# Graph attention over 8192 nodes: the order of transfers and of the first passes rearranged

### What does this kernel compute?

```python
h = maximum(layernorm(x), 0)                     # x: 8192 x 128 f32
Wh = h @ W                                       # W: 128 x 128
s1, s2 = Wh @ a[:128, 0], Wh @ a[128:, 0]        # a: 256 x 1
e = leaky_relu(s1[:, None] + s2[None, :], 0.2)   # 8192 x 8192
masked = where(adj > 0, e, -9e15)                # adj: 8192 x 8192 int32
out = x + elu(softmax(masked, axis=1) @ Wh)
```

### What was edited?

Unit 0 is loaded in 16 transfers of 128 KiB, counted by a semaphore of their own, with all of SyncE's ahead of the rows of chunk 3; ScalarE orders its second group of them behind the first deviations. `a` comes as one row and is turned to columns by two small matmuls. ScalarE orders units 2 to 4 later, in single groups in part, and calls one exponential ahead of the source factors, so that the table is loaded there. On VectorE z stands ahead of the second half of the gates, `take_products(1)` within the first half steps, and the statistics and seeds of chunk 3 later. TensorE warms with 6 matmuls in place of 16, starts the first chunk with the first group of `wh`, and turns chunk 2 in the second half of chunk 0.

```diff
--- before.py
+++ after.py
@@ -80,7 +80,7 @@
         hbuf = big[:, 6 * BAND:7 * BAND]
         ebuf = big[:, 7 * BAND:8 * BAND]
         s2_all = big
-
+        a_row = weights[0:1, 0, 0:2 * F]
 
         xn = [hbuf.rearrange("p (t f) -> p t f", f=F), obuf[:, :].rearrange("p (t f) -> p t f", f=F)]
         ht = ebuf.rearrange("p (s c) -> p s c", s=2)
@@ -93,6 +93,7 @@
         wext = sb("wext", [P, FE])
         wt = sb("wt", [P, P])
         a21 = sb("a21", [P, 2])
+        spare = sb("spare", [P, 1])
         stats = sb("stats", [P, NT, 6])
         mean = sb("mean", [P, NT])
         scale = sb("scale", [P, NT])
@@ -143,13 +144,15 @@
         w_in, a_in = sem("w_in"), sem("a_in")
         x_in = [sem(f"x_in{k}") for k in range(CHUNKS)]
         raw_in = [sem(f"raw_in{k}") for k in range(RAW_SLOTS)]
+        unit0_in = sem("unit0_in")
+        UNIT0_PIECES = 4 * QUAD
         r_stored, r_in = sem("r_stored"), sem("r_in")
         out_done = sem("out_done")
 
         consts = sem("consts")
         dve_chain, pool_chain, stats_done = sem("dve_chain"), sem("pool_chain"), sem("stats_done")
-        wt_turned, wt_ready, wa_done, wa_ready = (
-            sem("wt_turned"), sem("wt_ready"), sem("wa_done"), sem("wa_ready"))
+        wt_turned, a_turned, wt_ready, wa_done, wa_ready = (
+            sem("wt_turned"), sem("a_turned"), sem("wt_ready"), sem("wa_done"), sem("wa_ready"))
         squares_ready, norms_done, bias_ready, flag_ready = (
             sem("squares_ready"), sem("norms_done"), sem("bias_ready"), sem("flag_ready"))
         var_ready, std_ready, bound_ready = sem("var_ready"), sem("std_ready"), sem("bound_ready")
@@ -208,6 +211,15 @@
                 eng.dma_start(raw[group * SQ:(group + 1) * SQ, slot, :, :].rearrange("p (b q) j -> p b q j", q=4),
                               rows.rearrange("x b k q j -> x b (k q) j")).then_inc(raw_in[slot], 16)
 
+        def load_first_unit(eng, group, parts):
+            for b in parts:
+                rows = adj_runs[0][:, b, 0, :, group * RUN:(group + 1) * RUN]
+                eng.dma_start(raw[group * SQ:(group + 1) * SQ, 0, b * 4:(b + 1) * 4, :], rows).then_inc(unit0_in, 16)
+
+        def landed(band, u):
+            slot = u % RAW_SLOTS
+            return band * (UNITS // RAW_SLOTS * 64) + (u // RAW_SLOTS + (1 if slot else 0)) * 64
+
         def store_band(eng, band, groups, signal):
             for group in groups:
                 part = slice(group * SQ, (group + 1) * SQ)
@@ -235,12 +247,14 @@
             sp.dma_start(wext[:, 0:F], w).then_inc(w_in, 16)
             for group in (0, 1):
                 load_x(sp, 0, group)
-            for k in range(2):
-                sp.dma_start(a21[:, 1 - k:2 - k], a[k * F:(k + 1) * F, :]).then_inc(a_in, 16)
+            sp.dma_start(a_row, a.rearrange("f o -> o f")).then_inc(a_in, 16)
             for k in range(1, EARLY + 1):
                 for group in (0, 1):
                     load_x(sp, k, group)
-            for u in range(RAW_SLOTS):
+            load_first_unit(sp, 0, range(QUAD))
+            load_first_unit(sp, 1, range(QUAD))
+            load_rows(ROWS_BEHIND[0], (0, 1))
+            for u in range(1, RAW_SLOTS):
                 load_unit(sp, 0, u, (0, 1))
                 if u in ROWS_BEHIND:
                     load_rows(ROWS_BEHIND[u], (0, 1))
@@ -278,7 +292,8 @@
             def general_path():
                 for k in range(EARLY + 1 + RAW_SLOTS // 2, CHUNKS):
                     load_rows(k, range(4))
-                for k in range(RAW_SLOTS):
+                sp.wait_ge(unit0_in, UNIT0_PIECES * 16)
+                for k in range(1, RAW_SLOTS):
                     sp.wait_ge(raw_in[k], 64)
                 with sp.Fori(0, BANDS) as k:
                     for t in range(TILES):
@@ -411,7 +426,7 @@
             for k in range(EARLY + 1):
                 for group in (2, 3):
                     load_x(act, k, group)
-            load_unit(act, 0, 0, (2, 3))
+            load_first_unit(act, 2, range(QUAD))
 
             def normalise(n, odd):
                 if odd == 0:
@@ -449,6 +464,7 @@
                 nc.scalar.activation(scale[:, part], var[:, :], ACT.Sqrt).then_inc(std_ready, 1)
 
             deviations(0)
+            load_first_unit(act, 3, range(QUAD))
             act.wait_ge(norms_done, 1)
             nc.scalar.activation(bound[:, :], ps[:, 1, 0:2], ACT.Sqrt, scale=float(F)).then_inc(bound_ready, 1)
             normalise(0, 0)
@@ -458,12 +474,11 @@
             deviations(1)
             relu(0)
             relu(1)
-            load_unit(act, 0, 2, (2, 3))
+            nc.scalar.activation(spare[:, :], identf[:, 0:1], ACT.Exp)
 
             def safe_path():
                 def form_gates(band, u):
-                    turn = u // RAW_SLOTS + 1
-                    act.wait_ge(raw_in[u % RAW_SLOTS], band * (UNITS // RAW_SLOTS * 64) + turn * 64)
+                    act.wait_ge(raw_in[u % RAW_SLOTS], landed(band, u))
                     if not isinstance(band, int) or band * UNITS + u >= GATE_SLOTS:
                         act.wait_ge(turned_ready, band * UNITS + (u - GATE_SLOTS + 1))
                     nc.scalar.activation(gate[:, u % GATE_SLOTS, :, :], raw[:, u % RAW_SLOTS, :, :], ACT.Sign)\
@@ -501,7 +516,7 @@
                     nc.scalar.activation(ebuf, hbuf, ACT.Exp).then_inc(exp_ready, 1)
 
                 def first_words():
-                    act.wait_ge(raw_in[0], 64)
+                    act.wait_ge(unit0_in, UNIT0_PIECES * 16)
                     nc.scalar.activation(gate[:, 0, :, 0:P], raw[:, 0, :, 0:P], ACT.Sign).then_inc(first_gates, 1)
                     act.wait_ge(first_gates, 1)
                     act.wait_ge(first_half, 1)
@@ -524,14 +539,22 @@
                     source_factors(0)
                     source_factors(1)
                     first_words()
-                    load_rows(2)
                     exp_rows(0)
                     relu(2)
                     relu(3)
-                    load_ahead(1)
+                    load_unit(act, 0, 2, (2, 3))
+                    load_rows(2)
+                    load_unit(act, 0, 3, (2,))
                     for u in range(1, UNITS):
+                        if u == 2:
+                            load_unit(act, 0, 4, (2,))
                         form_gates(0, u)
-                        if 2 <= u < UNITS - 1:
+                        if u == 1:
+                            load_unit(act, 0, 3, (3,))
+                        if u == 2:
+                            load_unit(act, 0, 4, (3,))
+                            load_rows(4)
+                        if 3 <= u < UNITS - 1:
                             load_ahead(u)
                         n = u // 2
                         if u == 1:
@@ -603,7 +626,8 @@
                 store_last(act, 1, (2, 3))
 
             def general_path():
-                load_unit(act, 0, 3, (2, 3))
+                for u in (2, 3):
+                    load_unit(act, 0, u, (2, 3))
                 for group in (2, 3):
                     load_x(act, 4, group)
                 for n in range(1, CHUNKS):
@@ -680,11 +704,13 @@
 
             dve.wait_ge(wt_turned, 1)
             nc.vector.tensor_copy(wt[:, :], ps[:, 4, 0:P]).then_inc(wt_ready, 1)
+            dve.wait_ge(a_turned, 1)
+            nc.vector.tensor_copy(a21[:, :], ps[:, 5, 0:2]).then_inc(wt_ready, 1)
             for part in range(2):
                 statistics(0, part)
             variances(0)
             dve.wait_ge(wa_done, 1)
-            link(nc.vector.tensor_copy(wext[:, F:FE], ps[:, 5, 0:2]))
+            link(nc.vector.tensor_copy(wext[:, F:FE], ps[:, 6, 0:2]))
             dve.sem_inc(wa_ready, 1)
 
             v = wext[:, F:FD]
@@ -757,7 +783,7 @@
                     return nc.vector.transpose(turned[:, chunk, :, half * UNIT:(half + 1) * UNIT], words)
 
                 def second_words():
-                    dve.wait_ge(raw_in[0], 64)
+                    dve.wait_ge(unit0_in, UNIT0_PIECES * 16)
                     words = slice(P, 2 * P)
                     nc.vector.tensor_scalar(gate[:, 0, :, words], raw[:, 0, :, words], 0, None, ALU.is_gt)\
                         .then_inc(first_half, 1)
@@ -850,14 +876,14 @@
                     for v in range(STEPS):
                         weigh_half(v)
                         if v == 1:
-                            statistics(3, 0)
-                        if v == 3:
-                            statistics(3, 1)
+                            take_products(1)
+                        if v in (3, 5):
+                            statistics(3, v // 2 - 1)
                     turn_ahead(1)
                     dve.wait_ge(turned_ready, 2)
                     for v in range(STEPS):
                         weigh_other_half(v)
-                        if v == 1:
+                        if v == STEPS - 1:
                             seeds(3)
                         if v in (2, 3):
```

(33 more changed lines are left out.)

### What did one profiled run look like?

One profiled execution on the slowest core, in us unless ns is written; L12 is line 12 of the kernel. 1 busy time (PEld: TensorE's weight loads), 2 busy tenths in 40 slices (PEclk: granted clock), 3 DMA queues, 4 the chain that ended last, 5 costly groups with the idle time before them and its releaser, 6 DMA issues.

```text
span 971.2 us, 20838 instructions
## 1 busy us (share of the span) xinstructions
PE 948.6 (98%) x8429; PEld 944.6 (97%) x8429; DVE 857.2 (88%) x911; ACT 525.1 (54%) x323; POOL 59.9 (6%) x140
## 2 busy tenths in 40 slices
PE   4899999999999999999999999999999999999997
PEld 3899999999999999999999999999999999999997
DVE  4999889899888988899888998889888998889985
ACT  3788654555455555465446545555544644556421
POOL 3764200000000000000000000000000000000000
PEclk9999999999999999999999999999999999999999
DMA  9999999999999999999999999999999999999900
GB/s 251 327 345 340 316 256 296 324 289 352 327 302 292 295 336 302 295 289 307 329 291 295 281 341 300 299 285 291 341 300 291 282 315 320 295 305 275 259 0 25
DMA packets 276947, 280.75 MB, mean 289 GB/s; under 512 B 9696, under 2 KB 272032, under 8 KB 276896
## 3 DMA queue, kind: packets, MB, share of 16 engines
q1 hardware_dynamic: 140272, 143.61, 53.4%
q10 hardware_dynamic: 136624, 136.50, 50.6%
HBM read 275.84 MB, written 4.23 MB: 288 GB/s over the span
## 4 chain that ended last, share of the span: by engine, by line
PE 94%; DVE 2%; DMA 1%; POOL 1%; SPq 1%; issue 0%; ACT 0%; DVEq 0%; POOLq 0%
PE ps L1110 81%; PE ps L1187 12%; DMA raw<-in_adj 1%; PE ps L1082 1%; PE ps L1072 0%; DVE weights L775 0%; POOL big L320 0%; SPq L199 0%; POOL big L319 0%; DVE wh L714 0%; DVE big L757 0%; SPq L208 0%; POOL root L344 0%; DVE stats L652 0%; POOL root L345 0%
## 5 line engine op out<-in xcount | busy, mean ns | idle before, releaser
L1110 PE MATMUL ps<-wh,weights 128*128 (+1 forms) x7040 | 789.3, 275 | 1.1 <-DVE weights L781 1.1
L1110 PEld LDWEIGHTS ps<-wh,weights 128*128 128x128 f32 x7040 | 787.7, 192 | 1.2 <-issue 1.2
L781 DVE SCALAR_TENSOR_TENSOR weights<-big,beta 128x1024 f32<-128x1024 f32 x504 | 632.8, 1275 | 90.9 <-PE ps L1110 78.1
L469 ACT ACTIVATE gate<-raw 128x4096 uint8<-128x4096 int32 x127 | 459.7, 3620 | 355.3 <-DVE big L757 315.3
L757 DVE STREAM_TRANSPOSE big<-gate 128x1024 int32<-128x1024 int32 x128 | 158.5, 1238 | 0.0
L1187 PE MATMUL ps<-wh,weights 128*128 (+1 forms) x1024 | 115.0, 275 | 0.0
L1187 PEld LDWEIGHTS ps<-wh,weights 128*128 128x128 f32 x1024 | 114.6, 192 | 0.2 <-DVE weights L781 0.2
L496 ACT ACTIVATE big<-ps,rden 128x128 f32<-128x128 f32 x56 | 15.3, 384 | 13.6 <-issue 13.6
L1133 PE MATMUL ps<-wh,weights 128*128 128x129 f32 x128 | 16.4, 279 | 2.4 <-DVE weights L775 1.5
L1133 PEld LDWEIGHTS ps<-wh,weights 128*128 128x128 f32 x128 | 15.1, 191 | 3.5 <-DVE weights L775 2.3
L596 ACT ACTIVATE big<-ps,last_rden 128x128 f32<-128x128 f32 x8 | 2.6, 367 | 28.4 <-DVE last_rden L917 28.3
(11 more groups left out here) (103 smaller groups left out, 159.5 us busy)
## 6 DMA issues: line engine op xcount, KB each, us to landing
raw<-in_adj ACTq DMA_DIRECT2D x256, 512.0 KB, 10.7
raw<-in_adj SPq DMA_DIRECT2D x256, 512.0 KB, 11.3
out_x<-obuf SPq DMA_DIRECT2D x28, 128.0 KB, 9.4
big<-r_rows SPq DMA_DIRECT2D x6, 512.0 KB, 15.6
xs<-in_x ACTq DMA_DIRECT2D x16, 128.0 KB, 9.9
xs<-in_x SPq DMA_DIRECT2D x16, 128.0 KB, 10.3
out_x<-obuf SPq DMA_DIRECT2D x6, 64.0 KB, 1.7
out_x<-obuf ACTq DMA_DIRECT2D x2, 64.0 KB, 2.5
```

Of the source, the lines that this page charges most:

```text
L469: nc.scalar.activation(gate[:, u % GATE_SLOTS, :, :], raw[:, u % RAW_SLOTS, :, :], ACT.Sign)\
L781: nc.vector.scalar_tensor_tensor(weights[:, v % WT_SLOTS, :], rbc[:, half, :], beta[:, bass.ds(jt, 1)], turned_bytes[:, chunk, v // QUAD, ...
L1110: ins = nc.tensor.matmul(acc[half][:, t // BANK_TILES, t % BANK_TILES, 0:FD], weights[:, u % WT_SLOTS, t * P:(t + 1) * P], moving, start=s ...
```

### What were the times without the change?

| | before |
|---|---|
| time, median of 3 runs | 973.78 us (971.77 to 973.97) |
| profiled execution, own time | 972.9 us |
| its span | 971.2 us |
| TensorE busy | 948.6 us (98%) |
| VectorE busy | 857.2 us (88%) |
| ScalarE busy | 525.1 us (54%) |
| DMA | 280.75 MB, 289 GB/s on average |

### What was predicted before the run?

TensorE was taken to bound the kernel from chunk 1's first full step; 0.8 us of slack plus 1.5 us from unit 3 landing sooner gave a 2.3 us gain, from 973.78 to 971.5 us, range 968.3 to 974.6.

### Faster or slower?

The edit cost 0.68% of the run time.

| | before | changed |
|---|---|---|
| time, median of 3 runs | 973.78 us | 980.04 us (978.57 to 980.05) |
| profiled execution, own time | 972.9 us | 978.57 us |
| its span | 971.2 us | 976.9 us |
| TensorE busy | 948.6 us | 951.1 us |
| first chunk-1 step on TensorE | 49.51 us | 49.81 us |

The changed kernel is slower: the ratio is 1.0068, with a 95% interval of 1.0050 to 1.0086. The forecast was 971.5 us, 2.3 us faster, with a range up to 974.6 us.

What follows compares the result with a forecast made beforehand.

Steps and rivals of the forecast that it cites:

- TensorE bounds the kernel from the first full step of chunk 1 onwards: TensorE is fully busy from 50 us to 900 us, so only idle time ahead of 49.5 us can be gained.
- VectorE's wait of 1.29 us for GpSimd goes too: At 38.27 us VectorE waits 1.29 us for GpSimd; later seeds were to remove this wait.
- Unit 0 lands at about 17 us: Unit 0's bytes, landing at 20.99 us before, come at about 17 us with units 1 and 2 held back.
- First weights some 4 us sooner: In the opening, unit 0, ScalarE's order and table load, z and the row of a together bring them some 4 us.
- counted zero for the low clock: Fewer warm-up matmuls may lengthen the low clock (0.83 between 20 and 30 us); VectorE's 0.70 us half steps set the pace.
- The gain is 0.8 + 1.5 = 2.3 us: At chunk 1's start: 0.81 us of slack behind unit 3's gates, plus unit 3 landing 1 to 2 us sooner than 42.37.
- The strongest way to the other side: ScalarE's orders split around the gates of units 1 and 2 land its half of unit 3 2 us later; chance slower 0.11.

Runs made afterwards that it cites:

- this opening alone: The changed kernel with VectorE's seeds and TensorE's transposes and products at their places of before: 974.93 us, ratio 1.0014 (0.9997 to 1.0032).

### Why was the prediction wrong?

The main cause: the change puts VectorE's seeds of chunks 3 and 4 five to six steps further on. VectorE makes a first guess of the reciprocal root for GpSimd, which refines it, and ScalarE needs the result to normalise the chunk's rows. Late seeds, late roots, and ScalarE stands in its program order ahead of the gates and the orders for later adjacency units: the gates of unit 6 began at 72.10 us in place of 64.69, and TensorE ran short of weights. With the seeds put back alone, the changed kernel took 974.95 us (1.0016 of the kernel before on the same chip, 1.0000 to 1.0033) in place of 980.04 (1.0068, 1.0050 to 1.0086); with the late seeds alone put into the kernel before, it took 981.53 us (1.0075, 1.0055 to 1.0096). With only chunk 3's seeds put back it took 977.35 us (1.0042, 1.0029 to 1.0056), so on these medians each of the two late calls carries about half; the intervals touch or overlap, so the split is rough.

Point by point:

- **TensorE bounds the kernel from the first full step of chunk 1 onwards, so the change can only earn idle time ahead of 49.5 us.** That holds for a gain, and I used it as if it held for a loss too. That TensorE was full from 50 us on says nothing of how much slack the engines that feed it had, and the change moved work there. In the changed kernel it executed 46 matmul instructions fewer between 50 and 100 us, about 5.1 us.
- **VectorE's wait of 1.29 us for GpSimd goes too, since those seeds come later.** This is the step that failed. The wait does go, but I booked it as a gain, put the cost of late seeds at nothing and never asked who waits for them. That cost is nearly the whole loss: 1.0068 with the seeds late, 1.0016 with them back. GpSimd stood idle for them 8.04 us ahead of the roots of chunk 3 and 8.26 us ahead of those of chunk 4 in the changed kernel. For chunk 4 the roots ended at 68.9 us and ScalarE waited 4.8 us for them. Before, they ended at 56.6 us and ScalarE took them at 61.61 us, so there had been 5.0 us of slack, and the seeds moved 11.6 us, from 49.28 to 60.87 us. For chunk 3 the seeds moved 6.3 us, from 38.27 to 44.56 us, and the slack was 2.4 us: the roots ended at 44.6 us and ScalarE took them at 47.01. ScalarE then waited 1.8 us, and the gates of unit 4 began at 52.94 us in place of 50.09. Rows of the kernel before (VectorE's seeds, GpSimd's last operation and ScalarE's normalise, all of chunk 4), then one of the changed kernel (ScalarE's normalise of chunk 3):

```profile
49.28 0.16 DVE L678 TENSOR_SCALAR seed<-late_var 128x8 int32<-128x8 int32 x1
...
56.33 0.23 POOL L348 TENSOR_SCALAR shift<-root 128x8 f32<-128x8 f32 x1
...
61.61 1.65 ACT L423 ACTIVATE big<-xs,shift,scale 128x128 f32<-128x128 f32 x4
```

```profile
49.84 1.27 ACT L438 ACTIVATE obuf<-xs,shift,scale 128x128 f32<-128x128 f32 x3 [1.82 <-POOLq L364]
```

- **Unit 0 lands at about 17 us.** It landed at 19.16 us, against 20.99 before. With the late seeds alone in the kernel before, whose opening is unchanged, it landed at 19.77 us, and in other kernels with the new opening at 19.1 to 20.7 us. So most of the 1.8 us can be the spread from one execution to the next.
- **First weights some 4 us sooner.** TensorE began its first half step at 23.88 us against 26.67, 2.8 us sooner; with the late seeds alone in the kernel before it was 25.04 us, so part of this too can be spread. Part of it was given back at once: TensorE had then stood for 3.1 us, the granted clock between 24 and 28 us was 0.57 of full speed (0.70 before), and the first two half steps took 3.52 us against 2.02. I had counted zero for the low clock, as VectorE's 0.70 us half steps were to set the pace; here TensorE set it, at 1.76 us to a half step. The number of warm-up matmuls alone does not decide this: with TensorE's transposes put back, the opening with 6 of them stood for 2.1 us and took 2.02 us, and the kernel before with the late seeds alone, which has all 16, took 3.78 us.
- **The gain is 0.8 + 1.5 = 2.3 us, as unit 3 lands 1 to 2 us sooner.** The limit was right: chunk 1 is set by unit 3. The size of 1.5 was wrong. Unit 3's gates began at 43.42 us against 42.37, and with the seeds and TensorE's transposes put back at 43.41; chunk 1 started at 49.81 us, and 49.78. With ScalarE's orders of units 2 to 4 put back too, the gates began at 42.80 us and the time was 974.04 us (1.0019), not 2 to 3 us less, as it would be if those orders held unit 3 up. So it is not ScalarE's later orders that keep unit 3 from landing sooner. The DMA engines moved 315 to 344 GB/s between 20 and 50 us, against 321 to 345 before; that they alone set unit 3 is likely but not shown.
- **The strongest way to the other side is ScalarE's split orders, 975.0 us.** Wrong cause: this opening alone, with those orders in it, gives 974.93 us (1.0014, 0.9997 to 1.0032), not clearly slower than the kernel before, and with the orders put back it is no faster (974.04 us, 1.0019). That 974.93 lies near my 975.0 is chance. The loss came from a line of the diff that I had treated as a gain.
- The later transposes and products of chunks 2 and 3: with them put back and the seeds left late the kernel took 978.54 us (1.0047), so they are not the main cause. A share of about 0.2% isn't excluded there; with the seeds back, putting them back too changed nothing (974.95 and 974.93 us).

The Trainium skill, Perfetto Trace Analysis, section Tensor Engine Instruction (MATMUL, LD_WEIGHTS), says that the execution queues of ScalarE, VectorE and GpSimd are strictly first in, first out. The traces agree: the gates of unit 6, whose row shows no wait for bytes, began at 72.10 us, only when the normalise ahead of them had run (its last pieces began at 71.33 us and took 0.87 us).

### What carries over to other kernels?

Before counting a call that moves on one engine as free, follow its output to every engine that waits for it, and compare the shift with the slack of that consumer: here 11.6 us of shift met 5.0 us, and 6.3 us met 2.4. An engine at 6% busy (GpSimd) can still be a link between two busier ones. When TensorE shows 100%, the feeding engines can hold little slack behind it, and an earlier start is worth only as much as the next transfer allows.

### What did the runs show of the hardware?

GpSimd's small operations take very different times. The same 128x8 operation takes 0.20 us, or up to 1.32 us while VectorE forms weights (0.47 to 0.82 us beside the shorter weights of half steps). Rows of the changed kernel's GpSimd timeline, and VectorE's timeline over the same time:

```profile
61.32 1.16 POOL L358 TENSOR_TENSOR root<-seed 128x8 f32<-128x8 f32 x1 [8.26 <-DVE seed L703]
62.56 0.20 POOL L359 TENSOR_TENSOR root<-root,late_var 128x8 f32<-128x8 f32 x1
...
63.69 1.12 POOL L359 TENSOR_TENSOR root<-root,late_var 128x8 f32<-128x8 f32 x1
```

```profile
61.15 1.28 DVE L807 SCALAR_TENSOR_TENSOR weights<-big,beta 128x1024 f32<-128x1024 f32 x1
62.34 1.24 DVE L783 STREAM_TRANSPOSE big<-gate 128x1024 int32<-128x1024 int32 x1
63.51 3.63 DVE L807 SCALAR_TENSOR_TENSOR weights<-big,beta 128x1024 f32<-128x1024 f32 x3
```

An operation that starts while VectorE forms weights ends when that instruction ends (61.32 + 1.16 = 62.48, 61.15 + 1.28 = 62.43); while VectorE transposes, it takes 0.20 us. VectorE's gates of unit 0 (19.16 us, 1.23 us long, one operand in SBUF) held one as well: it began at 19.20 us and took 1.25 us. The 14 root operations of chunk 4 took 7.6 us from first start to last end (61.32 to 68.92), those of chunk 3 took 4.7 us (45.01 to 49.75), where VectorE stood idle for 2.14 us. The Trainium skill, SBUF — State Buffer, section Who interferes with whom, calls the port pair that VectorE and GpSimd share an exclusive lock; the rows agree for the weights, which read two SBUF operands.

The DMA engines can be full and slow. In the changed kernel they moved 346 GB/s between 60 and 69 us and 207 GB/s between 70 and 83 us, with both queues at work and the busy share as high (1.12 against 1.10); with seeds and transposes put back it was 344 GB/s in the same 13 us. Between 70 and 83 us the packets of the two queues took 64% and 48% of the 16 engines' time in the changed kernel, for 1.54 and 1.16 MB, against 56% and 54% for 2.26 and 2.20 MB in the other.

The slow stretch shows in every kernel with late seeds (208 to 245 GB/s at 70 to 80 us, against 326 and 343 with them back), so it comes with the stall, and a busy share alone would hide it. Why the rate falls was not found.
